# A decoder layer on one core: heads in pairs, values in larger groups, reciprocals by another route

### What does this kernel compute?

```python
def reference(x, ctx, ...):                       # x, ctx: (16, 256, 256)
    q, k, v = split(x @ W_attn + b_attn)          # 16 heads of 16, rotated by head index
    att = softmax(where(causal, q @ k.T / 4, -inf))
    x = layernorm(x + (att @ v) @ W_proj + b_proj)
    q, k, v = x @ Wq + bq, ctx @ Wk + bk, ctx @ Wv + bv   # 16 heads of 64
    att = softmax(q @ k.T / 8 + causal + slopes[h] * (i - j))
    x = layernorm(x + (att @ v) @ Wo + bo)
    x_q = clip(round(x / x_scale), -128, 127)     # x_scale = max|row| / 127
    return layernorm(x + (x_q @ wf.T) * x_scale * w_scale + bias)
```

### What does the change do?

Heads go through scores, masking and turning two by two: scores of a pair stand at even steps, the turn and the copy of the pair at odd steps, 3 steps behind its scores (before: one head at a time, 2 steps). `probs` has 4 slots in place of 2, `probsT` 12 in place of 6. Values are multiplied in groups of 8 heads in self-attention (before 4) and 4 in cross-attention (before 2), one step behind the group's last turn; all 16 heads of self-attention share one output bank, and so do 4 of cross-attention (before 8 and 2). The reciprocals are spread by GpSimd in place of ScalarE, turned by TensorE through a projection bank in five new units (n1, m0 to m3) of four turns each (before ten of two), copied out by ScalarE, and multiplied by VectorE over 512 columns. The units stand at other steps: k0, k1, v0 and v1 move from steps 1, 3, 8 and 9 of the following body to steps 24 to 28 of the batch's own. `ln_t` gets a second buffer, and GpSimd's work is put at given steps.

```diff
 UNITS = [
-    (0, "q0", -1), (1, "k0", -1), (2, "q1", -1), (3, "k1", -1), (7, "o2", -2), (8, "v0", -1),
-    (9, "v1", -1), (10, "q2", -1), (11, "xT", 1), (12, "k2", -1), (13, "qq", 1), (14, "q3", -1),
-    (15, "xqT", -2), (16, "kk", 1), (17, "ffn", -2), (18, "v2", -1), (19, "vv", 1), (20, "v3", -1),
-    (21, "k3", -1), (22, "ctxT", 0), (23, "o1", 0), (29, "x1T", 0),
+    (0, "q0", -1), (1, "q1", -1), (3, "m3", -2), (4, "k2", -1), (8, "o2", -2), (9, "xT", 1), (11, "q2", -1),
+    (12, "qq", 1), (13, "q3", -1), (14, "kk", 1), (15, "k3", -1), (16, "v2", -1), (17, "xqT", -2), (19, "n1", 0),
+    (19, "vv", 1), (20, "v3", -1), (21, "ffn", -2), (21, "ctxT", 0), (23, "o1", 0), (24, "m0", -1), (24, "k0", 0),
+    (25, "k1", 0), (27, "m1", -1), (27, "v0", 0), (28, "v1", 0), (29, "x1T", 0), (30, "m2", -1),
 ]
+GROUP_TURNED = {"n1": 8, "m0": 16, "m1": 20, "m2": 24, "m3": -4}
...
-O2_STEPS = (4, 5, 6, 7)
+O2_STEPS = (5, 6, 7, 8)
...
 def group_of(t):
-    size = 4 if t % STEPS < H else 2
+    size = 8 if t % STEPS < H else 4
...
# GpSimd
+            def spread(i, first):
+                heads = 16 if first % STEPS < H else 4
...
+                nc.gpsimd.tensor_copy(
+                    recip[:, o].rearrange("p (a d) -> p a d", a=2 * heads),
+                    recip_h[:, o, 0:2 * heads].unsqueeze(2).to_broadcast([P, 2 * heads, H * H // heads]),
+                ).then_inc(recip_ready, 1)
...
# ScalarE
+                elif what in GROUP_TURNED:
+                    act.wait_ge(full, before + 1)
+                    nc.scalar.copy(recip[:, out_parity(GROUP_TURNED[what])], pb[:]).then_inc(taken, 1)
...
-                        wait(act, turned, n - 1)
+                        wait(act, turned, n - 3)
...
# VectorE
+                    if t % 2 == 0:
+                        for u in (t, t + 1):
+                            if head := head_of(i, u):
+                                masked_max(u, head)
+                        first, end = group_of(t - 1)
+                        if end == t and head_of(i, first):
+                            invert(i, first, end - first)
+                    else:
+                        for u in (t - 3, t - 2):
+                            if head := head_of(i, u):
+                                copy_turned(i, u, head[3])
+                    for what in units_at(i, t - 1):
+                        if what in GROUP_TURNED:
+                            divide_values(i, what)
...
# TensorE
+                elif what in GROUP_TURNED:
+                    first = GROUP_TURNED[what]
+                    pe.wait_ge(recip_ready, out_use(i, first)[0] + 1)
+                    for c in range(2 * QT):
+                        done = nc.tensor.transpose(pb[:, c * P:(c + 1) * P],
+                                                   recip[:, out_parity(first), c * P:(c + 1) * P], ident[:])
...
-                    if head := head_of(i, t):
-                        if head[0] == 1:
-                            scores(i, t)
-                        elif t % 2 == 0:
+                    if t % 2 == 0:
+                        if head_of(i, t):
                             scores_of_pair(i, t)
-                    if head := head_of(i, t - 2):
-                        turn_probs(head[3], t % 2)
-                    first, end = group_of(t - 4)
-                    if end == t - 3 and head_of(i, first):
-                        times_v(i, first)
-                    if head_of(i, t - 4):
-                        turn_recip(i, t - 4)
+                        first, end = group_of(t - 3)
+                        if end == t - 2 and head_of(i, first):
+                            times_v(i, first)
+                    else:
+                        for u in (t - 3, t - 2):
+                            if head := head_of(i, u):
+                                turn_probs(u, head[3])
```

More of the change, by code:

```diff
@@ L48 @@
 UNITS = [
[4 rows of a table removed]
-]
-EARLY = ("k0", "v0", "k1", "v1", "k2", "v2", "k3", "v3")
-EARLY_STEP = 24
-MIDDLE_STEPS = (16, 19)
-O2_STEPS = (4, 5, 6, 7)
[4 rows of a table added]
+]
+GROUP_TURNED = {"n1": 8, "m0": 16, "m1": 20, "m2": 24, "m3": -4}
+EARLY = ("k2", "v2", "k3", "v3")
+EARLY_STEP = 26
+MIDDLE_STEPS = (14, 16)
+O2_STEPS = (5, 6, 7, 8)
 LOOP_FROM, LOOP_TO = 3, NB - 1
-OUT_USES = 2 + H // 2
+OUT_USES = 1 + H // 4
+HEAD_SLOTS, COPY_SLOTS = 4, 12
 def there(b):
@@ L89, in out_use @@
     if t < H:
[L90 to L94, removed]
+        use = 0 if isinstance(i, int) and i == 0 else OUT_USES * i - 4
+        return use, t < 8, t >= 8
+    p = (t - H) // 4
+    use = OUT_USES * NB - 4 + p if isinstance(i, int) and i == NB else OUT_USES * i - 3 + p
+    return use, True, True
 def copy_slot(t):
     t %= STEPS
-    return t % 6 if t < 24 else t % 4
-def group_of(t):
-    size = 4 if t % STEPS < H else 2
-    return t - t % size, t - t % size + size
+    return t % COPY_SLOTS if t < 24 else t % 8
 def slot_free(i, t):
@@ L126, in units_of @@
     if isinstance(i, int) and i == 0:
-        units += [(EARLY_STEP + n, what, (n + 1) % 2) for n, what in enumerate(EARLY)]
+        units += [(EARLY_STEP, what, (n + 1) % 2) for n, what in enumerate(EARLY)]
         units.sort(key=lambda u: u[0])
@@ L145, in bank_use @@
         return uses_before(0 if body == 1 and what in EARLY else body, what)
-    per_body = len(UNITS) // 2
     bank, first = uses_before(LOOP_FROM - back, what)
+    per_body = sum(u[2] == bank for u in units_of(LOOP_FROM))
     assert uses_before(LOOP_FROM + 1 - back, what) == (bank, first + per_body)
@@ L250, in build @@
         x_scale = sb("x_scale", [P, QT])
-        ln_t = sb("ln_t", [P, QT, C])
+        ln_t = [sb(f"ln_t{n}", [P, QT, C]) for n in range(2)]
         ln_s = [sb(f"ln_s{n}", [P, QT, 6]) for n in range(3)]
@@ L431, in deviation @@
                 nc.gpsimd.tensor_tensor(ln_r[n][:], ln_v[n][:], minus_half[:], ALU.pow).then_inc(ln_dev[n], 1)
-            def body(i):
[L434 to L472, removed]
@@ new lines, in spread @@
+            def spread(i, first):
+                heads = 16 if first % STEPS < H else 4
+                use, _, _ = out_use(i, first)
+                o = out_parity(first)
+                wait_alone(pool, recip_h_ready, use + 1)
+                if not isinstance(use, int) or use > 1:
+                    wait_alone(pool, out_taken, use if heads == 16 else use - 1)
+                nc.gpsimd.tensor_copy(
+                    recip[:, o].rearrange("p (a d) -> p a d", a=2 * heads),
+                    recip_h[:, o, 0:2 * heads].unsqueeze(2).to_broadcast([P, 2 * heads, H * H // heads]),
+                ).then_inc(recip_ready, 1)
@@ new lines, in high_less, with middle_less @@
+            def high_less(n, b):
+                wait_taken(pool, b - 1, ("qq", "kk")[n])
+                cs = slice(KC * n, KC * n + KC)
+                nc.gpsimd.tensor_tensor(qk1[:, cs], qk1[:, cs], parts[:, n, 0], ALU.subtract
+                                        ).then_inc(parts_ready, 1)
+            def middle_less(n, b):
+                cs = slice(KC * n, KC * n + KC)
+                pool.wait_ge(parts_ready, PARTS * b + 3 * n + 2)
+                nc.gpsimd.tensor_tensor(parts[:, n, 2], qk1[:, cs], parts[:, n, 1], ALU.subtract
+                                        ).then_inc(parts_ready, 1)
@@ new lines, in body @@
+            def body(i):
+                for t in range(STEPS):
+                    first, end = group_of(t - 1)
+                    if end == t and head_of(i, first) and out_use(i, first)[2]:
+                        spread(i, first)
+                    if there(i - 2):
+                        b = i - 2
+                        if t == 11:
+                            deviation(1, b)
+                        if t == 16:
+                            pool.wait_ge(xq_steps, 4 * b + 2)
+                            nc.gpsimd.tensor_tensor(resid3[:], x2[:], bf_b[:].unsqueeze(1).to_broadcast([P, QT, C]),
+                                                    ALU.add).then_inc(resid3_ready, 1)
+                        if t == 25:
+                            deviation(2, b)
+                    if there(i - 1) and t == 12:
+                        b = i - 1
+                        pool.wait_ge(ln_steps[0], LN_VECTOR * b + 5)
+                        wait(pool, ln_steps[1], LN_VECTOR * (b - 1) + 1 if there(b - 1) else 0)
+                        nc.gpsimd.tensor_tensor(resid2[:], x1[:], bo_b[:].unsqueeze(1).to_broadcast([P, QT, C]),
+                                                ALU.add).then_inc(resid2_ready, 1)
+                    if there(i + 1):
+                        b = i + 1
+                        if t == 13:
+                            high_less(0, b)
+                        if t == 15:
+                            middle_less(0, b)
+                            high_less(1, b)
+                        if t == 17:
+                            middle_less(1, b)
+                    if there(i) and t == 26:
```

(125 more changed lines are left out.)

88 lines of the change are left out of this document (27 added, 61 removed).

### What does the profiler show before the change?

One profiled execution on the slowest core, in us unless ns is written; L12 is line 12 of the kernel. 1 busy time (PEld: TensorE's weight loads), 2 busy tenths in 40 slices (PEclk: granted clock), 3 DMA queues, 4 the chain that ended last, 5 costly groups with the idle time before them and its releaser, 6 DMA issues.

```text
span 1196.1 us, 30394 instructions
## 1 busy us (share of the span) xinstructions
PE 1099.9 (92%) x8920; PEld 866.4 (72%) x8920; DVE 844.4 (71%) x3450; ACT 826.4 (69%) x2952; POOL 189.9 (16%) x214
## 2 busy tenths in 40 slices
PE   3578999999999999999999999999999999999984
PEld 3467687877868687786868778686877778786763
DVE  4636767677867767777776778777677777768564
ACT  3557777687766768676776867677686767776561
POOL 2020112020211202021120202112020211201011
PEclk9798999999999999999999999999999999999997
DMA  8560706034070703406070340707034070700000
GB/s 262 64 84 14 98 2 86 22 50 59 13 93 0 88 18 49 58 13 93 0 95 11 49 58 13 93 0 96 10 50 57 13 93 0 89 9 10 2 9 10
DMA packets 95445, 57.94 MB, mean 48 GB/s; under 512 B 5872, under 2 KB 94192, under 8 KB 95344
## 3 DMA queue, kind: packets, MB, share of 16 engines
q1 hardware_dynamic: 94912, 56.92, 32.1%
q10 hardware_dynamic: 432, 0.01, 0.0%
HBM read 40.13 MB, written 16.78 MB: 48 GB/s over the span
## 4 chain that ended last, share of the span: by engine, by line
PE 69%; DVE 15%; issue 9%; DMA 3%; ACT 1%; SPq 1%; DVEq 1%; POOL 0%; POOLq 0%
PE proj_bank L835 13%; PE probsT_bank L964 10%; PE score_bank L954 10%; PE proj_bank L927 9%; PE proj_bank L843 9%; PE out_bank L994 8%; DVE masked L722 5%; PE out_bank L1006 3%; PE proj_bank L850 3%; PE score_bank L940 3%; DVE probsT L732 3%; DMA k_st<-parts_dram 2%; DVE neg_max L722 2%; PE proj_bank L827 1%; DVE ln_s L639 1%
## 5 line engine op out<-in xcount | busy, mean ns | idle before, releaser
L554 ACT ACTIVATE probs<-masked,neg_max 128x128 f32<-128x128 f32 (+1 forms) x1024 | 458.8, 451 | 273.3 <-DVE neg_max L722 254.6
L732 DVE COPY probsT<-probsT_bank 128x384 f32<-128x384 f32 x512 | 283.2, 553 | 25.2 <-issue 16.6
L964 PE MATMUL probsT_bank<-ident,probs 128*128 128x128 f32 x1536 | 252.7, 280 | 10.9 <-ACT probs L554 6.6
L722 DVE CUSTOM_DVE_ANT_0 masked<-score_bank,mask 128x128 f32<-128x128 f32 (+1 forms) x512 | 160.8, 352 | 123.4 <-PE score_bank L940 120.4
L722 DVE CUSTOM_DVE_ANT_0 masked<-score_bank,alibi 128x128 f32<-128x128 f32 (+1 forms) x512 | 161.1, 352 | 113.7 <-PE score_bank L954 111.2
L964 PEld LDWEIGHTS probsT_bank<-ident,probs 128*128 128x128 f32 x1536 | 175.7, 142 | 64.4 <-issue 39.7
L554 ACT ACTIVATION_READ_ACCUMULATOR probs<-masked,neg_max 128x1 f32 x1024 | 194.5, 190 | 0.0
L994 PE MATMUL out_bank<-probsT,v 128*32 128x256 f32 (+3 forms) x2048 | 166.5, 335 | 0.7 <-DVE probsT L732 0.7
L954 PE MATMUL score_bank<-k,q 64*128 64x128 f32 (+1 forms) x1024 | 118.5, 349 | 26.2 <-DVE neg_max L722 24.0
L994 PEld LDWEIGHTS out_bank<-probsT,v 128*32 128x32 f32 (+1 forms) x2048 | 88.8, 122 | 62.5 <-issue 29.3
L927 PE MATMUL proj_bank<-wo_s,y2T 128*128 128x256 f32 x512 | 121.5, 382 | 0.0
(11 more groups left out here) (111 smaller groups left out, 2003.7 us busy)
## 6 DMA issues: line engine op xcount, KB each, us to landing
parts_dram<-parts SPq DMA_DIRECT2D x32, 384.0 KB, 3.3
q_st<-parts_dram SPq DMA_DIRECT2D x96, 128.0 KB, 5.6
k_st<-parts_dram SPq DMA_DIRECT2D x96, 128.0 KB, 9.8
x_in<-in_x SPq DMA_DIRECT2D x16, 256.0 KB, 4.3
c_in<-in_ctx SPq DMA_DIRECT2D x16, 256.0 KB, 4.4
out<-y_out SPq DMA_DIRECT2D x16, 256.0 KB, 10.8
k<-in_wk SPq DMA_DIRECT2D x1, 1024.0 KB, 9.2
v<-in_wv SPq DMA_DIRECT2D x1, 1024.0 KB, 11.3
```

The costliest lines, as they stand in the source:

```text
L554: done = nc.scalar.activation(probs[:, t % 2, lo:hi], masked[:, t % 2, lo:hi], ACT.Exp, bias=neg_max[:, t % 2, q:q + 1], scale=-1.0, accum ...
L722: done = nc.vector.tensor_tensor_reduce(out=masked[:, t % 2, lo:hi], in0=score_bank[t % 2][:, lo:hi], in1=(mask1 if kind == 1 else alibi[: ...
L732: nc.vector.tensor_copy(probsT[:, copy_slot(t - 2)], probsT_bank[t % 2][:, 0:SC]).then_inc(turned_copied, 1)
L964: done = nc.tensor.transpose(probsT_bank[s][:, c * P:(c + 1) * P], probs[:, s, c * P:(c + 1) * P], ident[:])
```

### What were the times without the change?

| | before |
|---|---|
| median of 3 runs | 1201.58 us |
| the profiled execution | 1198.16 us, span 1196.1 us |
| TensorE busy (PE) | 1099.9 us, 92% |
| VectorE busy (DVE) | 844.4 us, 71% |
| ScalarE busy (ACT) | 826.4 us, 69% |
| GpSimd busy (POOL) | 189.9 us, 16% |
| granted TensorE clock, mean | 0.983 |
| chain that ended last | PE 69%, DVE 15%, issue 9%, DMA 3% |

### What was expected?

TensorE was taken to bound the kernel. About 2 + 1.5 + 0.6 = 4 us of 69.8 per body, less some 0.9 us for new waits, gave 3.2 us in 15.5 bodies, 50 us: 1150 us, 8 in 10 between 1112 and 1190.

### Faster or slower?

The edit saved 3.7% of the run time.

The changed kernel takes 1156.09 us (median; 1153.91 to 1158.56), the kernel before 1200.71 us in the same comparison: a ratio of 0.9629, 95% interval 0.9607 to 0.9651. It is 44.6 us faster.

The account below looks back on a forecast made before the run.

Parts of the forecast that it names:

- the gain in idle time: In one 19.1 us stretch and the rest of the body: moved projections and a longer step close about 2 us per body.
- the gain in work: TensorE's turns of reciprocals and of probabilities take less time: 1.5 and 0.6 us per body.
- new waits: Waits that the new order adds in each body: some 0.9 us, taken off the gain.
- The thin steps: A 19.1 us stretch with few projections between heads, TensorE busy 17.21 us: most of its 1.9 us idle should close.
- the turns of the reciprocals: On TensorE, ten turns in twos (0.37 us each) become five in fours (0.44 us): 3.7 us become 2.2 us.
- switches: Probability turns right behind scores (0.48 against 0.33 us) fall away about eight times: up to 1.2 us, half counted.
- what ScalarE gave away: ScalarE's ten spreads of reciprocals, 0.39 us each, go to GpSimd; claimed to be off the path.
- The way to a slower kernel: TensorE waits at six value groups per body for two VectorE copies, about 1 us each: 1225 us; chance of slower 0.12.

### Why was the prediction right, and where its sum was not?

**The main cause.** The kernel is 44.6 us faster (1200.71 to 1156.09 us) because TensorE, which bounds it, has 2.57 us less to do in each body of 69.80 us (busy 67.45 us, then 64.88 us), and because the order in time was changed with it, so that this did not come back as waiting (idle 2.35 us, then 2.06 us). Both halves are needed. With k0, k1, v0 and v1 put back to their old steps, TensorE still had only 65.39 us of work per body, but idled for 4.86 us, and the kernel took 1196.55 us: of 44.6 us, about 40 were gone. With 2 in place of 3 steps between scores and turn it took 1221.64 us, because TensorE waited 3.5 us per body for exponentials that weren't ready and worked 1.90 us more. The moved projections alone, put into the kernel before, made it slower: 1219.65 us. All that concerns the order in time together, but with the heads one by one, the old groups and the old route of the reciprocals, took 1228.85 us.

**Right: what bounds the kernel, the direction and the size.** The forecast was 1150 us, from 3.2 us per body in 15.5 bodies. Measured are 2.86 us per body, which in 15.5 bodies make 44 us. That the sum came so near is in part luck: it had the gain in idle time 0.8 us too high and the gain in work 0.5 us too low.

**Mis-sized: idle time.** The prediction counted that the moved projections close about 2 us of idle time per body, less 0.9 us of new waits: 1.1 us net. Measured is 0.29 us. The thin steps did fill up: from the unit `o1` on TensorE was busy for 11.99 of 13.40 us before, and now is for 18.24 of 18.30 us. But new waits of 2.06 us stand in the place of the old ones, 1.43 us of them at the seam, where the loop's body begins anew (0.47 us there before): there VectorE does nothing for some 2 us, then the scores wait 0.86 us for its maxima and the values 0.57 us for its copies. What the moves are worth could not be read from the idle time before (2.35 us) at all: in the new order they spare about 40 us, in the old one they cost about 20 us. Idle time in a trace belongs to that order of work; with less work, but those four projections in their old places, a body idles for 4.86 us.

**Mis-sized the other way: TensorE's work.** Forecast were 1.5 us for the turns of the reciprocals and 0.6 us for switches, 2.1 us; measured are 2.57 us, differently made up: the turns of the reciprocals gave 0.7 us of their 1.5 us, those of the probabilities 1.0 us where 0.6 us was counted, and the value products, which the sum put at nothing, 0.9 us. Counted from the start of each matmul to the start of the next, with idle time taken out, the turns of the reciprocals fell from 2.74 to 2.05 us per body, those of the probabilities from 11.60 to 10.59 us, and the value products from 9.56 to 8.69 us, while the projections rose from 22.55 to 22.92 us. Most of it is the price of a change of tile shape. Scores of 64 rows start every 79 ns, but the work behind the last of them starts 306 ns after it; a full turn takes 118 ns from one to the next, but 202 ns where values of 32 or 64 columns follow. The change has 6 groups of values per body in place of 12; none stands behind turns any more, and four stand behind scores of 64 rows, where the 306 ns was paid before as well. The Trainium skill says on the page "TensorEngine Tiling (Array Packing)", under Key Properties, that a change of the tiling mode, not of the tile alone, drains TensorE. These rows agree with it; the page gives no time, and here it is some 0.1 to 0.2 us each.

**Work and waiting trade places.** With the values in groups of 4 and 2 again, in the changed kernel, TensorE's work rose by 1.17 us per body, just what the switches explain, but idle time fell by 0.91 us, and the kernel took 1159.10 us, 3 us more. So of the work saved, that of the groups was worth little time. The larger share lies, by elimination, with the pairwise order of the heads, the turns of the reciprocals through a projection bank, or the larger buffers (12 slots of `probsT`, shared output banks); these were not run apart, and how they divide it stays open.

**Right: what ScalarE gave away was off the path.** With the reciprocals spread by ScalarE again in place of GpSimd, in the changed kernel, the time was 1156.07 us, as without that.

**The way to a slower kernel** was named as TensorE waiting at the six groups of values, about 1 us each, for two VectorE copies. It came in part: two of the six wait, 0.57 us each; the other four do not.

### What carries over to other kernels?

Where one engine is busy for more than nine tenths and others feed it in program order, less work on it and the timetable of that work are one change: either alone can give nothing or cost time, here 1196.55 us with the less work on old steps and 1219.65 us with the new steps for the old work, against 1200.71 us before. So price a move of work not only by the idle time that the old trace shows, but by what the engine would wait for in the new order, and look also at the seam, where the loop's body begins anew. Keep matmuls of one tile shape together; but measure by the time, since saved switches can turn into waiting.

### What did the runs show of the hardware?

At the seam of the loop VectorE pauses in each body although its next input is ready, in the timeline of the changed kernel (start, us, engine, line, operation, in brackets the idle time before it):

```profile
619.11 0.29 DVE L738 CUSTOM_DVE_ANT_0 masked<-score_bank,mask 128x128 f32<-128x128 f32 x1 [2.19 <-issue]
```

The scores that it reads were started at 615.43 us, 3.7 us earlier. The chain of waits has two rows of VectorE's sequencer at the loop's own line (L341), one ahead of the last division and one at the end of the pause:

```profile
615.96 0.07 DVEq L341
...
618.76 0.06 DVEq L341
```

In the kernel before the seam has two pauses, of 1.51 us, which the profile puts down to a wait for TensorE's scores, and of 1.57 us, for which it names none ("issue"). The Trainium skill gives about 108 ns for a compare-and-branch (page "Advanced Engine Details and Errata", section Control Flow Timing); the pause of 2.19 us at the loop's branch is some twenty times that, so that figure alone does not price the seam. What fills the pause no run here shows.

TensorE's granted clock fell to half for 3.4 us in 2 of the 12 bodies of the loop (to 1.2 GHz from 2.4 GHz), each time behind the seam, where TensorE had been busy for 3.24 of 4.90 us and 3.19 of 4.80 us; such a body took 68.76 us in place of 66.94 us. The seam of a body that kept its clock looks alike (3.27 of 4.70 us).
